# The value products of an attention step, in two groups of 256 queries

### What does this kernel compute?

```python
q = (h @ w_q.T).reshape(B, S, NUM_HEADS, HEAD_DIM)      # likewise k and v
scores = jnp.einsum('bqhd,bkhd->bhqk', q, k) * HEAD_DIM ** -0.5
weights = jax.nn.softmax(scores, axis=-1)
out = jnp.einsum('bhqk,bkhd->bqhd', weights, v)
x = x + ga * (out.reshape(B, S, D_MODEL) @ w_o.T)
# then layer norm, modulation and the experts
```

### Which lines change?

The value tile of a step, made at one place behind column tile 1, is made in two halves of 256 queries: the first at the same place, the second behind column tile 3. The semaphore `value_mm`, which lets `acc` be copied and frees the tile of exponentials, is raised by the second half alone.

```diff
-            def value_tile(i, q):
+            def value_half(i, q, half):
                 u, t, kt = stream(i, q, LEAD_VALUE)
-                pe.wait_ge(s["exp_done"], 2 + XB * u + QH * (kt + 1))
-                if kt == 0:
+                cols = slice(half * CH // 2, (half + 1) * CH // 2)
+                if half == 0:
+                    pe.wait_ge(s["exp_done"], 2 + XB * u + QH * (kt + 1))
+                if kt == 0 and half == 0:
                     if t % 2 == 0:
                         pe.wait_ge(v_in[t // 2], 16 * (i + (q + LEAD_VALUE) // STEPS + 1))
                     if type(u) is not int or u > 0:
                         pe.wait_ge(s["acc_copied"], u)
                 for j in range(QH):
-                    mm = pe.matmul(acc[32 * j:32 * j + VC, :], v_st[:, t // 2, kt, j, :], probs[:, kt % PRING, j, :],
-                                   start=(kt == 0), stop=(kt == KT - 1))
-                mm.then_inc(s["value_mm"], 1)
+                    mm = pe.matmul(acc[32 * j:32 * j + VC, cols], v_st[:, t // 2, kt, j, :], probs[:, kt % PRING, j, cols],
+                                   start=(kt == 0 and half == 0), stop=(kt == KT - 1), skip_group_check=True)
+                if half == 1:
+                    mm.then_inc(s["value_mm"], 1)
...
                     if col:
                         col_tile(i, q, p)
-                    if value and p == 1:
-                        value_tile(i, q)
+                    if value and p % 2 == 1:
+                        value_half(i, q, p // 2)
```

### Where does the old version spend its time?

One profiled execution on the slowest core, in us unless ns is written; L12 is line 12 of the kernel. 1 busy time (PEld: TensorE's weight loads), 2 busy tenths in 40 slices (PEclk: granted clock), 3 DMA queues, 4 the chain that ended last, 5 costly groups with the idle time before them and its releaser, 6 DMA issues.

```text
span 492.2 us, 8289 instructions
## 1 busy us (share of the span) xinstructions
PE 435.4 (88%) x2470; PEld 125.0 (25%) x2470; DVE 367.6 (75%) x481; ACT 330.6 (67%) x644; POOL 30.3 (6%) x95
## 2 busy tenths in 40 slices
PE   6598799889898989898989898988989899999997
PEld 6323112212121212122121212121212123344442
DVE  6877888979788888788888888797978754354442
ACT  2533377777777777777777777777777777744442
POOL 2024101300000000000000000000000000000000
PEclk8956679999999999999999999999999999999999
DMA  5591700010001000100100010001000007012220
GB/s 143 137 246 26 235 24 0 4 51 13 18 2 49 14 17 8 40 29 0 35 21 21 0 48 12 16 0 48 12 16 2 2 1 278 23 50 78 85 65 21
DMA packets 25578, 23.28 MB, mean 47 GB/s; under 512 B 3778, under 2 KB 22724, under 8 KB 25428
## 3 DMA queue, kind: packets, MB, share of 16 engines
q1 hardware_dynamic: 25120, 22.81, 15.8%
q10 hardware_dynamic: 436, 0.20, 0.1%
HBM read 14.30 MB, written 7.36 MB: 44 GB/s over the span
## 4 chain that ended last, share of the span: by engine, by line
PE 65%; ACT 13%; issue 9%; DVE 7%; DMA 2%; ACTq 1%; POOL 1%; SPq 0%; DVEq 0%; POOLq 0%
PE ps L917 25%; PE ps L875 12%; ACT probs L508 12%; PE ps L893 10%; DVE negmax L697 6%; PE ps L945 6%; PE ps L952 6%; PE ps L833 2%; PE ps L904 2%; DMA w_nat<-in_L_attn_w_v_dram 1%; PE ps L937 1%; PE ps L838 1%; DMA k_buf<-k_rows 1%; ACTq L507 0%; POOL resid L396 0%
## 5 line engine op out<-in xcount | busy, mean ns | idle before, releaser
L508 ACT ACTIVATE probs<-ps 128x512 f32<-128x512 f32 x512 | 276.6, 595 | 93.0 <-PE ps L893 91.1
L697 DVE TENSOR_REDUCE negmax<-ps 128x1 f32<-128x1024 f32 x256 | 301.5, 1219 | 43.5 <-PE ps L875 43.0
L893 PE MATMUL ps<-q_buf,k_buf 50*128 50x512 bf16 x512 | 173.1, 389 | 19.5 <-ACT probs L508 11.3
L875 PE MATMUL ps<-k_buf,q_buf 48*128 48x512 bf16 x512 | 164.7, 402 | 25.0 <-DVE negmax L697 24.1
L917 PE MATMUL ps<-probs,v_st 128*9 128x512 f32 x1024 | 134.6, 598 | 0.0
L875 PEld LDWEIGHTS ps<-k_buf,q_buf 48*128 48x128 bf16 x512 | 35.6, 95 | 163.6 <-issue 86.3
L893 PEld LDWEIGHTS ps<-q_buf,k_buf 50*128 50x128 bf16 x512 | 37.9, 93 | 93.8 <-ACT probs L508 82.8
L782 DVE TENSOR_TENSOR probs<-probs,gate_b 128x512 f32<-128x512 f32 x32 | 22.2, 692 | 29.4 <-ACT probs L547 29.4
L547 ACT ACTIVATE probs<-ps 128x512 f32<-128x512 f32 x32 | 19.0, 597 | 30.1 <-PE ps L945 30.1
L945 PE MATMUL ps<-h_t,w_sb 128*128 128x512 f32 x64 | 32.8, 594 | 0.0
L952 PE MATMUL ps<-probs,w_sb 128*128 128x512 f32 x64 | 32.4, 593 | 0.0
(11 more groups left out here) (96 smaller groups left out, 164.9 us busy)
## 6 DMA issues: line engine op xcount, KB each, us to landing
w_sb<-in_L_ffn_w_dram SPq DMA_DIRECT2D x16, 256.0 KB, 2.7
q_buf<-q_rows SPq DMA_DIRECT2D x32, 96.0 KB, 2.1
k_buf<-k_rows SPq DMA_DIRECT2D x16, 192.0 KB, 3.2
gate_b<-gate_rows SPq DMA_DIRECT2D x1, 2048.0 KB, 7.3
q_rows<-split SPq DMA_DIRECT2D x3, 384.0 KB, 4.0
v_st<-v_all SPq DMA_DIRECT2D x8, 144.0 KB, 2.1
x_sb<-in_L_attn_x_dram SPq DMA_DIRECT2D x4, 256.0 KB, 4.9
q_buf<-mrow_sb SPq DMA_DIRECT2D x64, 2.0 KB
```

The costliest lines, as they stand in the source:

```text
L508: ac.activation(probs[:, kt % PRING, COL_HEADS[p], :], ps[:, col_bank(i, q, p), :], ACT.Exp, scale=SCALE).then_inc(s["exp_done"], 1)
L697: v.tensor_reduce(negmax[:, pair, par, t:t + 1], row_scores[m % 2].rearrange("p a k -> p (a k)"), AX.X, ALU.max, negate=True).then_inc(s[" ...
L875: mm = pe.matmul(row_scores[m % 2][:, a, :], q_buf[buf][rows, pair, t * P:(t + 1) * P], k_buf[buf // 2][rows, pair, a * 512:(a + 1) * 512] ...
L893: pe.matmul(ps[:, col_bank(i, q, p), :], k_buf[buf // 2][rows, pair, kt * P:(kt + 1) * P], q_buf[buf][rows, pair, :], start=True, stop=Tru ...
```

### What were the times without the change?

| | before |
|---|---|
| median of three runs | 494.45 us |
| profiled execution | 494.13 us, span 492.2 us |
| TensorE busy | 435.4 us (88%) |
| VectorE busy | 367.6 us (75%) |
| ScalarE busy | 330.6 us (67%) |
| share of the chain that ended last: TensorE / ScalarE / VectorE / issue | 65% / 13% / 7% / 9% |
| granted clock of TensorE, 100 us to the end | 1.00 of full speed |

### What happened to the run time?

Slower: a run takes 1.3% more time than it did.

The changed kernel took 500.37 us (median of 4, 500.13 to 502.7), the kernel before 495.57 us beside it; the ratio is 1.0126, 95% interval 1.0064 to 1.0187, slower by 1.3% (0.6 to 1.9%). The profiled execution took 500.4 us with a span of 498.5 us, 6.3 us more than the 492.2 of before.

What follows compares the result with a forecast made beforehand. A step was bound by the ring of 2.43 us and equally by VectorE's maxima, put at 2.5; 41 us saved less 17 at unit ends gave 24, taken as 20: 474 us, range 464 to 488.

Steps and rivals of the forecast that it cites:

- The ring inside a unit: Value tile, column tiles and exponentials in a step: 0.43 + 1.08 + 0.05 + 0.32 + 0.55 = 2.43 us, instead of 2.86.
- VectorE's two maxima: VectorE's two row maxima in each step: 2.36 to 2.44 us, said to bound the step equally.
- the 41 forecast for about 15: Steps with row scores: 0.36 us saved in each of about 115, 41 us in all.
- the 0.06 us of friction: Allowance on each step: "some friction" over the computed 2.43 us, putting a step at 2.5 us.
- The unit end: VectorE's copy of acc waits for the last half, delaying row scores: 1 to 1.2 us in some 15 units, 17 us.
- The clock: TensorE's granted clock: the prediction names no change of it and gives it no time.
- The longer program: TensorE's added instructions in each step: the prediction gives no cost for the loop's jump or for fetching instructions.
- Eight weight loads: TensorE, each step: eight more weight loads and one more change between the two matmul kinds, with no separate time given.
- The way to the other side: Half tile nearly 0.9 us: ring 2.8, only 7 us saved, unit ends cost 17 or more, 505 us; slower 0.08.
- the forecast of 20 saved: Whole kernel: net 24 us saved, taken as 20 because a half tile may cost more than half.

### Why was the prediction wrong?

The main cause of the slower time is the wait that the second value half brings to the end of each unit. The second half stands behind the last column tile, `acc` is complete only then, and VectorE's copy of it stands ahead of two maxima that TensorE needs. TensorE stood about 1.7 us at each unit end, and ran at half clock for some time behind most of them. With that copy alone moved between the two maxima, TensorE's program untouched, the kernel took 471.7 us, where the changed kernel took 500.4 and the kernel before 495.7. The second cause is the longer TensorE program: where its loop jumps back, twice, TensorE stood 2.3 and 2.7 us with no other engine or data to wait for; with its loop written out, and all else kept, the changed kernel took 488.1 us and had no such gap.

**The ring inside a unit: right.** The prediction had a step go from 2.86 to a bound of 2.43 us and put it at 2.5, because a value tile in two halves lets ScalarE's exponentials and TensorE's value products overlap. It measured 2.44 us, and a half tile 0.55 us. VectorE's two maxima take 2.44 us as well, as the prediction had also said, and VectorE ran without a break there, so that the trace does not tell which of the two bounds holds the step. The gain inside 13 units was 43.7 us, more than the 41 forecast for about 15; the 0.06 us of friction that the forecast added did not come.

**The unit end: seen, but sized too small.** The prediction named the wait for the copy and charged 1 to 1.2 us a unit, 17 us. The unit ends cost 1.96 us a unit more than before, 25.5 us in 13 units, without any fall of the clock (a unit took 22.00 us, of which eight steps are 19.52; before, 23.40 and 22.88). The timeline of such a unit splits its 2.48 us beyond eight steps: 1.82 in the wait, 0.58 in the four transposes of the finished output, under 0.1 elsewhere. The 0.52 of before has to be taken off, so the wait itself grew by about 1.3 us, near the forecast. The term that was missing is the transposes: they had cost nothing visible, as TensorE waited there anyway, and in the tighter ring a value half follows the one before them after 1.67 us instead of 1.09. This split is read from the timelines; no run tested the transposes alone.

**The clock: left out.** The prediction kept the granted clock at 1.00, as the profile of before showed it from 100 us to the end, and put nothing down for it. The new stall let the granted clock fall to 0.50 behind 11 of the 14 unit ends from 86 to 394 us. In the 11 units without a jump that cost 9.6 us. With seven matmuls whose result is not used put into the wait, VectorE's wait staying as it was, units without a jump came to 22.00 us (but for the first and the last) and the kernel to 491.8 us: the lower clock follows from TensorE standing idle there, not from the wait as such.

**The longer program: taken as free.** "Eight weight loads" a step more were counted as TensorE time only, and as such they cost next to nothing: with both halves at the old place a unit took 23.44 us against 23.40. But the loop body had grown. The split alone, without the move, took 505.8 us, all of the loss in the two units where the loop jumps back, and 495.7 us with the loop written out as well, not to be told from the 494.7 of the kernel before beside it (ratio 1.0027, 0.9996 to 1.0057). In the changed kernel the two units with a jump took 11.0 us more than the 22.00 of a plain unit: 5.0 of it are the gaps, the rest goes with a stretch of some 10 us at half clock round each. The Trainium skill, page "Runtime: NRT & Kernel Launch", section "Instruction fetch mechanics", says that a taken branch to code outside what the engine holds must fetch it by DMA before the engine goes on; the trace agrees in what it shows, as all that moves near such a gap is instructions, one transfer of 0.9 us from 0.3 us ahead of it. From 190 to 380 us, two more turns of the loop, the kernel before had no transfer on that instruction queue where the changed kernel had 17, and its body (four units with whole value tiles) has no gap. A transfer by itself costs nothing that shows: with the loop written out the changed kernel had 26 from 60 to 430 us and no gap. How long a body may be before this begins, and what fills the rest of the 2.3 us once the transfer has landed, stays open.

**The way to the other side: wrong mechanism.** The prediction let the kernel end slower if a half tile took nearly as long as a whole one. Half a tile took 0.55 of 0.98 us, and two in a row took 0.98. The kernel was slower for the three reasons above. Without clock and jump the 13 units would stand at -18 us (-43.7 + 25.5). That this is near the forecast of 20 saved is in part luck, as the steps gave more than forecast and the unit ends took more. Clock and jumps, both put at nothing, took 20.6 back, and the first copy and the last two units, outside of that count, another 4.

### What carries over to other kernels?

When a piece of work moves later in a step, look up who waits for its last part, and where that wait stands in the other engine's program: here one copy placed between two maxima instead of ahead of both was worth 28.7 us, and in the kernel without the halves about 5. A stall of TensorE costs more than its length if the clock falls behind it, so read the granted clock in windows round each periodic stall before calling it cheap. When TensorE gets more instructions inside a loop, count the loop's jump among the costs and look there for idle time that no other engine ends.

### What did the runs show of the hardware?

- The granted clock fell to 0.50 for about 3.4 us behind a stall of 1.68 us that came once in 22 us, behind 11 of 14 such stalls from 86 to 394 us (some 10 us where the gap at a jump came on top); the stalls of before, at most 1.2 us on the same wait, left it at 1.00.
- TensorE's gap at a jump back of its loop was 2.3 and 2.7 us in the changed kernel, up to 4.4 us with seven more matmuls a unit, and absent with whole value tiles. VectorE and ScalarE stood as well (3.20 and 3.51 us), and the clock was at 0.50 already or fell to it in the gap.
- Float32 matmuls of four heads in four groups of columns took 0.98 us as eight records of 512 columns, and 0.98 us as sixteen of 256: halving them had no fixed cost that shows. A half with score matmuls on both sides took 0.55.
